# Two sequences of expert products placed inside the last turns of a pipelined tower, one normalisation on another engine, and new places for the steps

## The chip, the cores and the metric

One core of one Trainium2 chip runs the whole program. The metric is device time in microseconds; three runs of the kernel before took 1190.32, 1190.38 and 1191.15 us, median 1190.38 us. All arithmetic is float32.

## The reference

The reference embeds 32 sequences of 512 tokens (128 features), adds a gated delta-rule attention layer to them, and adds a mixture of eight experts whose routing is a Sinkhorn normalisation followed by a top-64 choice for each expert in each sequence. Cut to what matters here:

```python
h = take(idx2vec, x)                                     # 32 x 512 x 128
h = h + attention(layernorm(h))                          # q,k,v: projection, 4-tap causal conv, silu; delta rule; gated norm; output projection
x2 = layernorm(h)
gate_logits = x2 @ gate_weight                           # 8 experts
gates = sinkhorn(gate_logits, 8 iterations)
vals, idx = top_k(gates over tokens, 512 // 8)           # 64 tokens for each expert
h = h + scatter_set(idx, (x2[idx] @ experts) * vals)     # where experts overlap, the last one stands
```

## The kernel before, in words

A sequence is four chunks (`NC`) of 128 tokens. The tower is a software pipeline of seven stages: fetch, gather, project, product, invert, scan, finish. In turn t, fetch works on sequence t, gather on t-1, and so on to finish on t-6, so 32 sequences take 38 turns. Turn numbers in this document count from 0, and turn t scans sequence t-5. Each engine has its own instruction list with no scheduler behind it: in each turn an engine walks through 13 slots of 64 fine places (`SLOTS`, `FINE`, 832 in all), and a step stands in the order of the fine place given in its `if slot == ...` line. A place is an order within one engine and not a time; engines meet at semaphores alone, and an engine that waits holds back everything behind it.

- *PE* (L521 on): in every turn the inversion of a 128x128 triangular matrix per chunk in six doubling levels (L601 to L633), the scan with its chain over four chunks (L642), and the projections and products of the other stages. Three shared PSUM banks order much of this: `PA[0]` holds the q, k, v and gate projections in turn and then the transposed input, `PA[1]` the chunk products, `PD` the steps of finish.
- *ACT* copies out of PSUM, silu, exp and log; *DVE* takes the convolution taps (L1057), the norms and the products by element; *POOL* fetches rows by index (`rows`, L408: an index copy and four indirect DMAs) and does inverse roots (`inverse_root`, L403) and products between SBUF operands.
- *Finish* normalises the output of attention, projects it, adds it to `hall`, computes the second layer norm and sends the normalised input `x2` to DRAM for the expert part, and its logits to DRAM for the Sinkhorn part. The second norm is `norm_stats`, `norm_aggr`, `norm_var` on DVE, `inverse_root` into `rs2` on POOL (place 690), and `normalize` (L1025): four DVE instructions, one a chunk, that subtract the mean and multiply by `rs2` (L1238, place 754). PE then transposes x2 (L688) and multiplies by the gate weights (L692).
- *The routing* of sequences 0 to 15 (half 0) runs inside turns 22 to 35, as k = 0 to 13 (`solve_part`): k 0 to 5 the Sinkhorn iterations, k 6 to 9 one round each of the top-64 search (`top_round`, L1294: one MAX8 and one MATCH_REPLACE8), k 10 and 11 two rounds each, k 12 and 13 the weights `wt`. In the Sinkhorn turns PE waits in `solve_read` (L765) at the start of slots 3, 5, 7 and 9 until DVE has read the sums out of a bank that PE is about to write.
- *The expert part* comes after turn 37. For each of 128 chunks PE multiplies x2 (loaded back into `kT`, here called `xb`) by all eight experts' weights into two banks (L832, 128x512 each, two passes each); DVE adds four experts into `acc` (L1415), ACT scales the other four into `part` (L1009: `Kd` or `gate`, by turns), POOL adds them up and writes `ob` (L507 to L518), SyncE stores it. Three pairs of banks are used in rotation (`RUN`). The routing of sequences 16 to 31 (half 1) runs among these chunks, from chunk 1 to chunk 57; chunk 64 is the first that needs its result.

The lines that set the start of the expert part:

```python
for n in range(SEQS):                                          # PE, after pipeline(pe, iteration)
    pe.wait_ge(batch_in[n % RING], 16 * (n // RING + 1))
    for c in range(NC):
        u = n * NC + c
        if before(u) is not None:
            pe.wait_ge(acc_e[3], before(u) + 1)                # L827: DVE is done with this pair of banks
            pe.wait_ge(part_ready, before(u) + 1)              # ACT too
```

Of the kernel before, what the change touches and what calls it, by code (L numbers as in the profile page):

```python
# [38 lines left out]
NC = TOKENS // CHUNK  # L39
# [6 lines left out]
RING = 4  # L46
# [9 lines left out]
RUN = 3  # L56
PE_BANK = 512
# [39 lines left out]
def tower(nc, ids_d, table_d, weights_d, consts_d, out_d, x2_d, logit_d):  # L97
# [7 lines left out]
    with ctx:  # L105
# [106 lines left out]
        part = (Kd, gate)  # L212
# [32 lines left out]
        def half(odd, a):  # L245
# [21 lines left out]
            oproj_p h2_ready ln2_stats ln2_aggr ln2_var ln2_rstd x2_ready x2_tp x2T_ready logit_p lg_ready""".split()  # L267
# [66 lines left out]

        def before(g):

            return max((o for o in range(g) if slot_of(o) == slot_of(g)), default=None)
# [8 lines left out]
        def _(sp_):  # L346
# [7 lines left out]
            def iteration(k, fetch, gather, project, product, invert, scan, finish):  # L354
                if k is not None and k >= STAGES + 5:
                    q = k - STAGES - 5
                    sp_.wait_ge(s["O_ready"], SEQS - RING + q + 1)
                    load(q)
# [39 lines left out]
        def _(pool):  # L398
# [24 lines left out]
            def fetch_part(slot, n, q, j):  # L423
                if slot == 1:
                    rows(n, q, j)

            def gather_part(slot, n, q, j):
                if slot == 65:
                    inverse_root(rs1[:, :], ve1[:, :], n, s["ln_var"], s["ln_rstd"])
                if slot == 434:  # L430
# [5 lines left out]
                if slot == 449:  # L436
# [5 lines left out]
            def project_part(slot, n, q, j):  # L442
                if slot == 577:
# [5 lines left out]
            def product_part(slot, n, q, j):  # L449
                if slot == 513:  # L450
# [3 lines left out]
                if slot == 514:  # L454
# [4 lines left out]
                if slot == 562:  # L459
                    inverse_root(rss[:, :], ss[:, :], n, s["ss_ready"], s["rss_ready"])  # L460
                if slot == 641:
# [7 lines left out]
                if slot == 642:  # L469
# [6 lines left out]
                if slot == 643:  # L476
# [30 lines left out]
            for n in range(SEQS):  # L507
                p = n % 2
                pool.wait_ge(part_ready, n * NC + NC)
                pool.tensor_tensor(sums[:, 0], part[p][:, 0], part[p][:, 1], ALU.add)  # L510
                pool.tensor_tensor(sums[:, 1], part[p][:, 2], part[p][:, 3], ALU.add).then_inc(sum_ab, 1)
# [4 lines left out]
                if n >= 2:  # L516
                    pool.wait_ge(out_stored[p], 16 * (n // 2))
                pool.tensor_tensor(ob[:, p], acc[:, p], sums[:, 2], ALU.add).then_inc(out_ready, 1)  # L518

        @block.tensor  # L520
        def _(pe):  # L521
# [11 lines left out]
            def gather_part(slot, n, q, j):  # L533
                if slot == 754:
# [6 lines left out]
            def project_part(slot, n, q, j):  # L541
                if slot == 1:
                    pe.wait_ge(s["xT_ready"], n + 1)
                    pe.matmul(PA[0][:, :], w[:, W_Q:W_Q + D], xT[:, :], start=True, stop=True).then_inc(proj_p["q"], 1)  # L544
                if slot == 257:
                    pe.wait_ge(tap["q"][TAPS - 1], n + 1)
                    pe.matmul(PA[0][:, :], w[:, W_K:W_K + D], xT[:, :], start=True, stop=True).then_inc(proj_p["k"], 1)  # L547
                if slot == 449:
                    pe.wait_ge(tap["k"][TAPS - 1], n + 1)
                    pe.matmul(PA[0][:, :], w[:, W_V:W_V + D], xT[:, :], start=True, stop=True).then_inc(proj_p["v"], 1)  # L550
                if slot == 641:
# [9 lines left out]
            def product_part(slot, n, q, j):  # L561
                if slot == 2:
# [5 lines left out]
                if slot == 114:  # L568
# [5 lines left out]
                if slot == 129:  # L574
# [5 lines left out]
                if slot == 193:  # L580
# [4 lines left out]
                if slot == 513:  # L585
# [4 lines left out]
                if slot == 818:  # L590
# [4 lines left out]
                if slot == 820:  # L595
# [72 lines left out]
            def finish_part(slot, n, q, j):  # L668
                p = q % 2
                if slot == 321:  # L670
# [7 lines left out]
                if slot == 385:  # L678
# [4 lines left out]
                if slot == 819:  # L683
# [6 lines left out]
                if slot == 821:  # L690
# [90 lines left out]

            pe.wait_ge(wo_ready, 1)
# [24 lines left out]
            def solve_between(u):  # L807

                n, c = divmod(u, NC)
                if u == 4:  # L810
                    pe.wait_ge(s["lg_ready"], SEQS)
                    turn(1, 0)
                if 5 <= u < 5 + 2 * (SINKHORN - 1):
                    (col_sums if (u - 5) % 2 else row_sums)(1, (u - 5) // 2)
                if u == 5 + 2 * (SINKHORN - 1):
                    last_rows(1, 0)
                if u == 55:
                    higher(1, 0)
                if u == 57:
                    turn_back(1, 0)  # L820

            for n in range(SEQS):
                pe.wait_ge(batch_in[n % RING], 16 * (n // RING + 1))
                for c in range(NC):
                    u = n * NC + c
                    if before(u) is not None:
                        pe.wait_ge(acc_e[3], before(u) + 1)  # L827
                        pe.wait_ge(part_ready, before(u) + 1)
# [641 lines left out]
```

## Time and profile before

| | |
|---|---|
| median of three runs | 1190.38 us |
| the profiled execution | 1191.57 us |
| its span (first to last instruction) | 1189.7 us |
| PE busy | 1059.8 us (89%) |
| DVE busy | 922.4 us (78%) |
| ACT busy | 772.4 us (65%) |
| POOL busy | 719.3 us (60%) |
| mean granted clock of TensorE | 0.98 |

All stretches below are in microseconds from the start of the span. The tower runs up to about 936.7, the expert part from there to 1185. An engine's busy time is a union of its instructions; a chain of waits follows the last instruction back through what released it.

### The profile page before, as it was taken

To read this page: it belongs to the slowest core of one execution; us is meant where nothing else is said; L and a number is where in the kernel's file an instruction comes from. 1 tells how busy PE (TensorE), PEld (TensorE's weight loads), DVE (VectorE), ACT (ScalarE), POOL (GpSimd) and SP (SyncE) were. 2 spreads that over 40 slices of the span, in tenths; PEclk is the share of its full clock that TensorE was granted. 3 is DMA by queue.
4 is the path that set the end of the run, shared out by engine and by line. 5 is a ranking of instruction groups with operands and counts; after the bars stand their busy time and mean duration, and the time that the engine had idled before them with its cause. 6 is when DMAs were issued, how large, how long until landed. Compare 5 with 4: busy or idle time off the path is not lost.

```text
span 1189.7 us, 21753 instructions
## 1 busy us (share of the span) xinstructions
PE 1059.8 (89%) x6396; PEld 786.9 (66%) x6396; DVE 922.4 (78%) x3386; ACT 772.4 (65%) x2053; POOL 719.3 (60%) x837
## 2 busy tenths in 40 slices
PE   1689999999999999988998899999786799999996
PEld 0468888788887887877777677787664363444442
DVE  2568998899998998987887799898743467776665
ACT  1367778777777777776666677777643345666664
POOL 6566676776777766764555566654321245667776
PEclk9989999999999999999999999999998799999999
DMA  3000000100001000010000001100000111222221
GB/s 111 18 25 21 29 29 29 55 28 27 27 27 54 27 27 29 28 42 24 28 29 28 28 28 33 51 19 11 19 19 28 36 54 55 75 66 88 72 71 44
DMA packets 36137, 45.79 MB, mean 38 GB/s; under 512 B 4432, under 2 KB 20944, under 8 KB 36048
## 3 DMA queue, kind: packets, MB, share of 16 engines
q1 hardware_dynamic: 31952, 36.33, 9.3%
q0 software_dynamic: 4096, 8.40, 2.5%
q8 instruction: 41, 0.67, 0.2%
q14 instruction: 48, 0.39, 0.1%
HBM read 19.02 MB, written 17.30 MB: 31 GB/s over the span
## 4 chain that ended last, share of the span: by engine, by line
PE 55%; DVE 24%; ACT 12%; issue 7%; POOL 2%; DMA 0%; ACTq 0%; DVEq 0%; POOLq 0%
PE bank L832 16%; PE bank L621 5%; PE bank L631 4%; DVE vT L1057 3%; PE bank L692 3%; PE bank L544 3%; ACT L865 2%; DVE st L1036 2%; PE bank L547 2%; PE bank L583 2%; DVE Kd L1179 2%; PE bank L598 2%; DVE x L1029 2%; DVE Ym L1193 2%; ACT vT L850 2%
## 5 line engine op out<-in xcount | busy, mean ns | idle before, releaser
L832 PE MATMUL bank<-w,kT 128*128 128x512 f32 x512 | 228.3, 599 | 3.8 <-DVE PT L1415 3.8
L832 PEld LDWEIGHTS bank<-w,kT 128*128 128x128 f32 x512 | 95.0, 190 | 125.1 <-issue 106.9
L920 ACT ACTIVATE T<-bank 128x512 f32<-128x512 f32 x192 | 114.4, 596 | 80.0 <-PE bank L631 76.3
L419 POOL DMA_INDIRECT h_in<-table_dram,idx x128 | 125.9, 983 | 57.6 <-issue 31.1
L621 PE MATMUL bank<-T,Bo 128*128 128x128 f32 x768 | 125.8, 287 | 23.0 <-DVE r_tok L1278 6.2
L631 PE MATMUL bank<-Ym,Ro 128*128 128x128 f32 x768 | 127.7, 289 | 19.8 <-DVE Ym L1193 16.0
L631 PEld LDWEIGHTS bank<-Ym,Ro 128*128 128x128 f32 x768 | 101.2, 191 | 51.8 <-ACT Ro L928 18.3
L621 PEld LDWEIGHTS bank<-T,Bo 128*128 128x128 f32 x768 | 103.6, 193 | 41.2 <-ACT T L920 17.0
L928 ACT ACTIVATE Ro<-bank 128x256 f32<-128x256 f32 x192 | 73.0, 380 | 82.0 <-PE bank L624 79.0
L457 POOL TENSOR_TENSOR Ec<-earg,cj 128x512 f32<-128x512 f32 x32 | 33.3, 1040 | 140.9 <-DVE cj L1154 140.9
L1415 DVE SCALAR_TENSOR_TENSOR PT<-bank,wt,PT 128x128 f32<-128x128 f32 x384 | 110.7, 340 | 0.1
L406 POOL TENSOR_TENSOR rs<-ve,minus_half 128x4 f32<-128x4 f32 x64 | 66.6, 1040 | 72.9 <-DVE ve L1050 71.5
L1009 ACT ACTIVATE Kd<-bank,wt 128x128 f32<-128x128 f32 x256 | 73.0, 368 | 49.7 <-PE bank L832 49.7
L1193 DVE TENSOR_TENSOR Ym<-bank,cst 128x256 f32<-128x256 f32 x192 | 80.3, 418 | 32.1 <-PE bank L621 31.2
L1009 ACT ACTIVATE gate<-bank,wt 128x128 f32<-128x128 f32 x256 | 73.0, 368 | 48.2 <-PE bank L832 48.2
L1415 DVE SCALAR_TENSOR_TENSOR PT<-bank,wt,hall 128x128 f32<-128x128 f32 x128 | 44.6, 349 | 75.0 <-PE bank L832 74.4
L406 POOL TENSOR_TENSOR rstd<-ms,minus_half 128x4 f32<-128x4 f32 x32 | 32.5, 1014 | 83.3 <-DVE ms L1217 83.2
L1057 DVE SCALAR_TENSOR_TENSOR vT<-bank,w,vT 128x511 f32<-128x511 f32 (+2 forms) x96 | 71.4, 744 | 11.8 <-ACT vT L850 11.4
L1057 DVE SCALAR_TENSOR_TENSOR qT<-bank,w,qT 128x511 f32<-128x511 f32 (+2 forms) x96 | 71.2, 742 | 4.4 <-ACT qT L850 4.3
L1057 DVE SCALAR_TENSOR_TENSOR kT<-bank,w,kT 128x511 f32<-128x511 f32 (+2 forms) x96 | 70.9, 739 | 4.5 <-ACT kT L850 4.4
L624 PE MATMUL bank<-cst,T 128*128 128x128 f32 x384 | 73.8, 274 | 0.0
L481 POOL COPY Bo<-Braw 128x256 f32<-128x256 f32 x192 | 67.9, 398 | 0.0
(199 smaller groups left out, 2857.7 us busy)
## 6 DMA issues: line engine op xcount, KB each, us to landing
hall<-h_in SPq DMA_DIRECT2D x32, 256.0 KB, 2.4
x_dram<-x2T SPq DMA_DIRECT2D x32, 256.0 KB, 2.0
kT<-x_dram SPq DMA_DIRECT2D x32, 256.0 KB, 2.7
out_dram<-qg SPq DMA_DIRECT2D x32, 256.0 KB, 2.3
h_in<-table_dram,idx POOLq DMA_INDIRECT x128
w<-weights_dram SPq DMA_DIRECT2D x1, 844.5 KB, 4.4
cst<-consts_dram SPq DMA_DIRECT2D x1, 768.0 KB, 6.2
logit_dram<-lg SPq DMA_DIRECT2D x32, 16.0 KB
```

The costliest lines, as they stand in the source:

```text
L406: pool.tensor_tensor(dst, src, minus_half[:, :], ALU.pow).then_inc(dst_ready, 1)
L419: pool.indirect_dma_start(out=h_in[:, p, c, :], out_offset=None, in_=table_d, in_offset=bass.IndirectOffsetOnAxis(ap=idx[:, p, c:c + 1], a ...
L621: mm = pe.matmul(PY[:, cols(a)], Bo[:, q % 2, l, a], half(0, a), start=True, stop=True)
L624: mm = pe.transpose(PO[:, cols(a)], half(1, a), ident)
L631: mm = pe.matmul(blocks(PT_[:, 2 * D * a:2 * D * (a + 1)], l, 0), Ro[:, a], Ym[:, a], start=False, stop=True, skip_group_check=True)
L832: mm = pe.matmul(bank[2 * slot_of(u) + h][:, :], xb[:, n % RING, c * D:c * D + D], w[:, W_EXP + PE_BANK * h:W_EXP + PE_BANK * (h + 1)], st ...
L920: a = act.activation(T[:, :, :].rearrange("p (t a) (h w) -> p t (a h) w", t=2, w=LEVELS[l]), halves(PT_[:, :], l), ACT.Copy)
L928: act.activation(Ro[:, :, :], chunks(PO[:, 0:2 * D]), ACT.Copy).then_inc(r_ready, 1)
L1009: a = act.activation(part[p][:, e, c], bank[2 * slot_of(u) + 1][:, e * D:e * D + D], ACT.Copy, scale=wt[:, n, c, 4 + e:5 + e])
L1057: dve.scalar_tensor_tensor(out=dst[:, i:], in0=PA[0][:, 0:TOKENS - i], scalar=w[:, at:at + 1], in1=dst[:, i:], op0=ALU.mult, op1=ALU.add). ...
L1193: dve.tensor_tensor(Ym[:, :, :], chunks(PY[:, 0:2 * D]), cst[:, at:at + D].unsqueeze(1).broadcast_to([D, 2, D]), ALU.mult).then_inc(ym_rea ...
L1415: dve.scalar_tensor_tensor(out=acc[:, p, c], in0=bank[2 * slot_of(u)][:, e * D:e * D + D], scalar=wt[:, n, c, e:e + 1], in1=acc[:, p, c] i ...
```

## The change

Three things are changed together.

1. *Early chunks.* The first eight chunks of the expert part (sequences 0 and 1) move into the last two turns: `EARLY` puts chunks 0 and 1 behind slots 4 and 8 of turn 36 and chunks 2 to 7 behind slots 1, 2, 4, 7, 8 and 9 of turn 37, on PE (`products`), ACT (`parts`) and DVE (`chunk`). The parts of sequence 0 go to a free buffer (`spare`). The main loop starts with chunk 8, and the routing of half 1 is counted from there, with its top-64 rounds every third chunk where it was every fourth. POOL's sums stay behind the whole tower.
2. *The second normalised input on POOL.* The four instructions of `normalize` leave DVE; POOL gets two of 128x512: `x2 = hall - mean` at place 562 and `x2 = x2 * rs2` at place 705.
3. *New places* for nearly all steps of project, product, gather and finish on all four engines. Among them: POOL's row fetch goes from 1 to 129 and thereby behind the `Bo` copies, PE's k and v projections go from 257 and 449 to 193 and 385, DVE's statistics of the second norm from 578 to 434, DVE's `Braw` from 449 to 577, ACT's copy of the transposed input from 707 to 818.

The diff, cut (`...` where lines are left out; of the moved steps a part is shown):

```diff
+EARLY = ((4, 8), (1, 2, 4, 7, 8, 9))
+FIRST = sum(len(e) for e in EARLY)
...
+        def early(k, slot):
+
+            at = EARLY[k - STAGES - 7] if k >= STAGES + 7 else ()
+            if slot % FINE == 60 and slot // FINE in at:
+                return at.index(slot // FINE) + (len(EARLY[0]) if k > STAGES + 7 else 0)
+            return None
...
@@ POOL @@
             def fetch_part(slot, n, q, j):
-                if slot == 1:
+                if slot == 129:
                     rows(n, q, j)
 
             def gather_part(slot, n, q, j):
-                if slot == 65:
+                if slot == 258:
                     inverse_root(rs1[:, :], ve1[:, :], n, s["ln_var"], s["ln_rstd"])
...
             def finish_part(slot, n, q, j):
-                if slot == 498:
+                if slot == 257:
                     inverse_root(rstd[:, :], ms1[:, :], n, s["ms1_ready"], s["rstd_ready"])
-                if slot == 690:
+                if slot == 449:
                     inverse_root(rs2[:, :], ve2[:, :], n, s["ln2_var"], s["ln2_rstd"])
+                if slot == 562:
+                    if not (isinstance(n, int) and n == 0):
+                        pool.wait_ge(s["x2_tp"], n)
+                    pool.wait_ge(s["ln2_aggr"], n + 1)
+                    pool.tensor_tensor(x2[:, :, :], hall[:, bass.ds(n, 1)].rearrange("p a c d -> p (a c) d"),
+                                       mv2[:, :, 0:1].broadcast_to([D, NC, D]), ALU.subtract).then_inc(s["x2_centered"], 1)
+                if slot == 705:
+                    pool.wait_ge(s["x2_centered"], n + 1)
+                    pool.wait_ge(s["ln2_rstd"], n + 1)
+                    pool.tensor_tensor(x2[:, :, :], x2[:, :, :], rs2[:, :].unsqueeze(2).broadcast_to([D, NC, D]),
+                                       ALU.mult).then_inc(s["x2_ready"], 1)
...
@@ PE @@
+            def products(u):
+
+                n, c = divmod(u, NC)
+                if c == 0:
+                    pe.wait_ge(batch_in[n % RING], 16 * (n // RING + 1))
...
+                if before(u) is not None:
+                    pe.wait_ge(acc_e[3], before(u) + 1)
+                    pe.wait_ge(part_ready, before(u) + 1)
...
+                    if k is not None and early(k, slot) is not None:
+                        products(early(k, slot))
...
+            for u in range(FIRST, SEQS * NC):
+                products(u)
+                solve_between(u - FIRST)
...
@@ DVE @@
-                if slot == 3:
+                if slot == 243:
                     norm_var(mv1, ve1, n, s["ln_aggr"], s["ln_var"])
...
-                if slot == 449:
+                if slot == 577:
                     dve.wait_ge(s["cj_ready"], n + 1)
                     dve.wait_ge(s["E_ready"], n + 1)
...
-                if slot == 578:
+                if slot == 434:
                     dve.wait_ge(s["h2_ready"], n + 1)
                     dve.sem_inc(passed, 1)
                     norm_stats(h, st2, s["ln2_stats"])
...
-                if slot == 754:
-                    normalize(h, mv2, rs2, x2, n, s["ln2_rstd"], s["x2_ready"])
...
+                if 20 <= v < 20 + 3 * (TOP // 8) and v % 3 == 2:
+                    top_round(1, (v - 20) // 3)
...
+                    if k is not None and early(k, slot - 3) is not None:
+                        chunk(early(k, slot - 3))
```

## Rows read from the trace of the kernel before

**Rows 1.** The page: busy time of each engine, and the granted clock in 40 slices.
```profile
PE 1059.8 (89%) x6396; PEld 786.9 (66%) x6396; DVE 922.4 (78%) x3386; ACT 772.4 (65%) x2053; POOL 719.3 (60%) x837
...
PEclk9989999999999999999999999999998799999999
```

**Rows 2.** Timeline, ACT: the scan's output copy ends turns 8, 16, 24, 25, 30 and 31.
```profile
184.03 0.60 ACT L942 ACTIVATE O<-bank 128x512 f32<-128x512 f32 x1
...
382.36 0.60 ACT L942 ACTIVATE O<-bank 128x512 f32<-128x512 f32 x1
...
597.40 0.61 ACT L942 ACTIVATE O<-bank 128x512 f32<-128x512 f32 x1
...
628.24 0.61 ACT L942 ACTIVATE O<-bank 128x512 f32<-128x512 f32 x1
...
769.17 0.60 ACT L942 ACTIVATE O<-bank 128x512 f32<-128x512 f32 x1
...
795.05 0.60 ACT L942 ACTIVATE O<-bank 128x512 f32<-128x512 f32 x1
```

**Rows 3.** Busy time by stretch: its length, PE, PEld, DVE, ACT, POOL, clock, DMA.
```profile
184.00:382.40 198.40, 193.12 (x1409) 161.09 (x1408) 179.98 (x681) 154.53 (x386) 139.43 (x177) 1.00 0.10 33
900.60:920.10 19.50, 13.44 (x56) 9.17 (x56) 6.47 (x25) 5.14 (x17) 2.01 (x2) 0.77 0.11 37
920.10:936.70 16.60, 6.15 (x20) 3.32 (x19) 4.53 (x19) 2.95 (x11) 2.01 (x2) 0.50 0.11 34
1070.00:1170.00 100.00, 100.00 (x234) 44.07 (x233) 65.33 (x232) 66.17 (x232) 72.43 (x59) 1.00 0.24 74
```

**Rows 4.** Chain of waits in 382 to 432: start, length, engine, line.
```profile
384.09 0.86 PE bank L544 x2
...
404.30 0.86 DVE x L1029 x3
```

**Rows 5.** Waits of POOL in one steady turn (407.7 to 432.4): total, times, longest.
```profile
POOL Ec L457 <- DVE cj L1154: 3.5, 1, 3.5
...
POOL rstd L406 <- DVE ms L1217: 1.4, 1, 1.4
...
POOL h_in L419 <- issue: 1.2, 4, 0.3
...
POOL h_in L419 <- POOL idx L415: 0.8, 1, 0.8
...
POOL rs L406 <- DVE ve L1050: 0.4, 1, 0.4
```

**Rows 6.** Groups by line, whole run: busy us, mean ns | idle before them.
```profile
L1029 DVE TENSOR_SCALAR x<-hall,mv,rs 128x128 f32<-128x128 f32 (+1 forms) x128 | 35.7, 346 | 2.6 <-POOL rs L406 2.4
L439 POOL TENSOR_TENSOR xn<-xn,rs 128x512 f32<-128x512 f32 x32 | 33.3, 1039 | 2.5
...
L1297 DVE MAX8 top<-work2a 128x8 f32<-128x512 f32 x7 | 4.8, 685 | 0.0
...
L1299 DVE MATCH_REPLACE8 work2a<-top,work2a 128x512 f32<-128x512 f32 x7 | 4.7, 676 | 0.0
```

**Rows 7.** Timeline, DVE: four products of two SBUF operands, in two turns.
```profile
415.91 1.81 DVE L1222 SCALAR_TENSOR_TENSOR on<-O,rstd,gate 128x128 f32<-128x128 f32 x4
...
905.14 1.14 DVE L1222 SCALAR_TENSOR_TENSOR on<-O,rstd,gate 128x128 f32<-128x128 f32 x4 [0.68 <-POOL rstd L406]
```

**Rows 8.** Waits in two Sinkhorn turns (597 to 659): total, times, longest.
```profile
PEld bank L621 <- DVE r_tok L1278: 4.1, 4, 1.3
```

**Rows 9.** Chain of waits at the end of the last turn and in the first products.
```profile
930.87 1.02 POOL rs L406
...
931.91 1.13 DVE x L1029 x4
...
934.89 1.87 PE bank L692 x2
936.76 8.51 PE bank L832 x17
```

More of the change, by code:

```diff
@@ L211, in tower, with part @@
         acc = PT[:, 0:2, :, :]
-        part = (Kd, gate)
+        spare = free[:, 2 * TOKENS:6 * TOKENS].rearrange("p (e c d) -> p e c d", e=4, d=D)
+        def part(n):
+            return spare if n == 0 else Kd if n % 2 else gate
         sums = Vn[:, 0:3, :, :]
@@ L945, in finish_part @@
                 p = q % 2
-                if slot == 130:
+                if slot == 65:
                     act.wait_ge(s["O_ready"], n + 1)
@@ L975, in solve_part, with parts @@
                         turned(0, a)
+            def parts(u):
+                n, c = divmod(u, NC)
+                if u == 0:
+                    act.wait_ge(wt_ready[0], PARTS[0])
+                if u == SEQS // 2 * NC:
+                    act.wait_ge(wt_ready[1], PARTS[1])
+                if n == 1 and c == 0:
+                    act.wait_ge(s_p, SEQS * NC)
+                if n == 2 and c == 0:
+                    act.wait_ge(s["on_ready"], SEQS)
+                if n >= 2 and c == 0:
+                    act.wait_ge(sum_ab, n - 1)
+                act.wait_ge(y_chunk, u + 1)
+                for e in range(4):
+                    a = act.activation(part(n)[:, e, c], bank[2 * slot_of(u) + 1][:, e * D:e * D + D], ACT.Copy,
+                                       scale=wt[:, n, c, 4 + e:5 + e])
+                a.then_inc(part_ready, 1)
             def iteration(k, fetch, gather, project, product, invert, scan, finish):
@@ L994, in iteration @@
                         solve_part(slot, k)
+                    if k is not None and early(k, slot - 3) is not None:
+                        parts(early(k, slot - 3))
             pipeline(act, iteration)
-            act.wait_ge(wt_ready[0], PARTS[0])
-            for n in range(SEQS):
-                p = n % 2
-                if n >= 2:
-                    act.wait_ge(sum_ab, n - 1)
-                for c in range(NC):
-                    u = n * NC + c
-                    if u == SEQS // 2 * NC:
-                        act.wait_ge(wt_ready[1], PARTS[1])
-                    act.wait_ge(y_chunk, u + 1)
-                    for e in range(4):
-                        a = act.activation(part[p][:, e, c], bank[2 * slot_of(u) + 1][:, e * D:e * D + D], ACT.Copy,
-                                           scale=wt[:, n, c, 4 + e:5 + e])
-                    a.then_inc(part_ready, 1)
-                    if u == 4:
-                        turned(1, 0)
+            for u in range(FIRST, SEQS * NC):
+                parts(u)
+                if u == FIRST + 4:
+                    turned(1, 0)
         @block.vector
@@ L1214, in finish_part @@
                 p = q % 2
-                if slot == 132:
+                if slot == 114:
                     dve.wait_ge(s["o_sq"], n + 1)
@@ new lines, in chunk @@
+            def chunk(u):
+                n, c = divmod(u, NC)
+                if u == 0:
+                    dve.wait_ge(wt_ready[0], PARTS[0])
+                    dve.wait_ge(s["O_ready"], SEQS - 2)
+                dve.wait_ge(y_chunk, u + 1)
+                if n >= 2 and c == 0:
+                    dve.wait_ge(out_ready, n - 1)
+                expert(u, 0)
+                if u:
+                    expert(u - 1, 2)
+                expert(u, 1)
+                if u >= FIRST:
+                    solve_between(u - FIRST)
+                if u:
+                    expert(u - 1, 3)
+                if u >= FIRST:
+                    solve_after(u - FIRST)
```

303 lines of the change are left out of this document (146 added, 157 removed).

## The prediction

> **What bounds the kernel now.** I read the page first, then the timeline for the length of the turns, then busy time by stretch, then the chain of waits inside one turn. The page [rows 1] has no single full engine: PE 89%, DVE 78%, and a clock that is down in two slices alone, those of the end of the tower. So the kernel has to be cut into stages. A plain full turn takes (382.36 - 184.03)/8 = 24.79 us [rows 2]; there are 17 of them (turns 5 to 21). A Sinkhorn turn takes 628.24 - 597.40 = 30.8 us (k 0 to 5, six turns), one with a top-64 round 795.05 - 769.17 = 25.88 us (four).
>
> In the plain turn PE's weight loads alone take 161.09/8 = 20.1 us [rows 3]. They follow each other without a gap nearly everywhere; only behind the four 512-wide products PE streams on, 0.86 us for two passes [rows 4] whose loads take 0.3, so 0.56 more each. That is 22.4 us of PE that no order of steps takes away, and 2.4 us of a turn in which PE waits. DVE is busy 179.98/8 = 22.5 us. The chain of waits runs through PE in the first half of a turn and through DVE in the last third, where the four x2 instructions stand in it, one quarter of the way (404.04) and three (404.30 on, 0.86 us) [rows 4]. So PE and DVE set the turn together, and the page's shares don't show it.
>
> How much a turn owes to DVE can be read off. A top round puts 0.69 + 0.68 = 1.36 us on DVE [rows 6] and nothing on PE, and those turns are 25.88 - 24.79 = 1.09 us longer [rows 2]: 0.8 us of turn for each us of DVE.
>
> The last two turns are another stage: PE is busy 13.44 of 19.5 us and 6.15 of 16.6, at a granted clock of 0.77 and 0.50, that is 1.2 GHz through all of the last one [rows 3]. They are one chain of latencies. The expert part behind them is the opposite: PE 100.0 of 100 us with 234 passes recorded, 0.427 us each, 1.71 us a chunk [rows 3].
>
> **The change part by part.** The sum is made on the profiled execution, 1191.6 us (span 1189.7 and 1.9 around it). The median of the runs is 1.2 us below it, so 1.2 comes off at the end.
>
> *Early chunks.* Eight chunks leave the main loop: 8 x 1.71 = 13.7 us. The loop's first 17 passes take 8.51 us [rows 9] where 17 x 0.427 = 7.3 would do, since the first ones run at 1.2 GHz after the sparse turn; if the loop starts behind other products, 1.2 us of that goes too. The cover is the idle time of PE, 6.1 + 10.4 = 16.5 us, against 13.7 needed. It isn't free: PE, DVE and ACT take their chunk in order, so chunk 3 on DVE (place 191) stands ahead of `on` (242), and chunk 4 on PE stands between the transposes of `on` and the output projection. I count the lateness of the steps behind: about 1.9 us for `on`, 1.1 for the projection, and in turn 36 about 1.4 and 1.1 in the scan's chain (a product of 1.71 us where PE had waits of 0.4 to 0.6). Also x2 on POOL is longer here: after the statistics stood rs 1.02 and x 1.13 [rows 9]; now the inverse root, the subtraction and the product stand in one queue, 1.02 + 2 x 1.04 [rows 6], 0.95 us more in each of the two turns. Together +7.4. Against it stands the clock: a logit product that takes 1.87 us [rows 9] should take about 1.0, and of the 6.15 us of the last turn half, 3.1, come back at 2.4 GHz, of turn 36 some 2; and the statistics of turn 36 no longer wait behind the scan's W for c = 3, which I put at 2. So -7.1. I set the two turns at 0, bounds -4 and +4. POOL's sums for sequence 0 start only after its last x2 and take four steps; chunk 8 on DVE waits for them: +0.9. The part: -13.7 - 1.2 + 0.9 = **-14.0**, bounds -18 and -10.
>
> *x2 on POOL.* In every turn with finish DVE loses 35.7/32 = 1.12 us [rows 6], at 0.8 a gain of 0.9 us. POOL gets two steps of 128x512; `xn` is the same form, 1.04 us each [rows 6], 2.08 us a turn. Is there room? POOL is busy 139.43/8 = 17.4 us [rows 3]; 1.2 + 0.8 us of its gaps belong to the row fetch itself and stay, 3.5 + 1.4 + 0.4 = 5.3 us are waits for DVE [rows 5]. 17.4 + 2.0 + 5.3 = 24.7 is the turn. With x2 the queue is 21.5 us without any wait for DVE. Of such waits one must stay: the root for the first norm (258) now waits for `ve` (243 on DVE), which stands behind `on`, which itself needs POOL's `rstd` (257): 1.14 [rows 7] and 0.3 around it, 1.4 us. That makes 22.9 us, and the waits for silu(q), `cj` and `ve` of finish, which stand later now, I put at 0 to 1.2. So POOL's own loop takes 23 to 24 us: beside PE's 22.4 it becomes a second bound of the plain turn, just under today's 24.79.
>
> `on` (four products of two SBUF operands) took 1.81 us where a POOL step ran beside its start and 1.14 where POOL was idle [rows 7]: the two hold each other up. In the new order POOL waits for `ve` while `on` runs, so this 0.7 is not paid; but `kdec`, `zabs`, `knorm` and the steps of g, small and of two SBUF operands, fall beside POOL's x2, R0 and Bo, and may wait for them; they are near the end of the turn's chain. I take 0.3 us for that, bounds 0 and 1.4 (two meetings of 0.7). The Trainium skill, "Perfetto Trace Analysis", section "Optimizing Scalar/DVE Operations", says that the two engines share a read port of SBUF, so that moving operations between them might not help. The rows agree that there is a lock; by that rule the x2 part of the sum would be 0 instead of a gain of 0.6.
>
> *New places.* No instruction is added by them. In a plain turn the k and v projections move up by a slot on PE (a thirteenth of a turn, 1.9 us), so `PA[0]` comes free earlier and the taps, which held the gate projection (559) in the last third, get slack; `Braw` moves back to where the x2 steps stood, with the product behind it; the index fetch goes behind `Bo`, which the next turn's first level needs. What that takes from PE's 2.4 us of waits hangs on many small places, and I count nothing beyond the 0.9 of x2, less 0.3: **-0.6** a plain turn, bounds 0 (the gain is lost in waits) and -1.3: 17 x -0.6 = -10.2.
>
> Sinkhorn turns: PE waits for DVE's sums, 4.1/2 = 2 us a turn for `r_tok` alone [rows 8]; what is taken off DVE comes off nearly whole, though one more tap now stands ahead of the second point and `h` ahead of the third. -0.8 each, bounds 0 and -1.5: 6 x -0.8 = -4.8. Turns with a top round (place 688): DVE now waits there for the later product of `Braw`, so the 1.36 us fall partly into a gap: -1.1 each, bounds 0 and -1.6: 4 x -1.1 = -4.4. The two turns with two rounds: -0.6 each, -1.2. Turns 34 and 35, and the filling of the pipeline: 0, within 2.
>
> Top rounds of half 1 every third chunk: three chunks on PE are 5.1 us, more than DVE's share with one round, as with four: 0.
>
> *Sum:* -14.0 - 10.2 - 4.8 - 4.4 - 1.2 = -34.6; 1191.6 - 34.6 = 1157.0, less 1.2: **1156 us**.
>
> **The rivals.**
> 1. *The turns get no shorter.* POOL's lock gives back what DVE loses: two meetings of 0.7 us make 1.4, more than 1.12. For it: `on` at 1.81 [rows 7]. Against: the places keep the longest such step away from POOL. Only the early chunks count: 1190.4 - 14 = 1176 us.
> 2. *The clock stays at 1.2 GHz in the last turn.* A pass then takes about 0.87 us instead of 0.43 (the logit's two passes take 1.87 [rows 9]), six chunks 21 us, and PE's 6.15 beside them: 27 us instead of 16.6. For it: the clock there is 0.50 now [rows 3]. Against: the main loop's first 17 passes lose 1.2 us in all, three passes at half speed, and chunks 2 and 3 are eight passes on end. +10: 1166 us.
> 3. *POOL's queue becomes the turn, slower than before.* The waits for DVE don't shrink to fit. If all 5.3 us [rows 5] stay, a plain turn is 21.5 + 5.3 = 26.8, 2.1 longer than 24.7; 17 of those, and four top-round turns at +1, are +39.7, with -14.0 and the Sinkhorn turns' -4.8 it comes to +21: 1211 us. It decides from waits of 3.2 us on, and the total turns slower at about 3.7. For it: POOL's row fetch now stands directly ahead of `rstd`, which `on` needs. Against: `rstd` waited 1.4 us for its input and xn's steps went ahead of it.
> 4. *The new places fill PE.* The plain turn falls to PE's 22.4 and POOL's loop stays under it, the others by as much: 2.2 x 29 + 14 = 78: 1112 us. Against: POOL's 22.9 even without further waits.
>
> **How the numbers follow.** Chances: forecast 0.58 (1138 to 1174 with its terms at their bounds half-way), rival 1 0.18, rival 2 0.10, rival 3 0.10, rival 4 0.04. Predicted 1156. The range reaches from the forecast's low end, 1137, to rival 1 with its early chunks at -12, 1178; outside are rivals 3 and 4 and the edges of the forecast, about 0.2. A change of 0.2% (2.4 us) is about what a measurement of this kernel can tell from none. Faster: 0.58 + 0.18 + 0.10 + 0.04 = 0.90; rival 3 reaches down to waits at which the total is even, of its 0.10 I give 0.02 to the same time and 0.08 to slower.
>
> **What the profile after would show.** Plain turns of about 24.2 us by the scan's output copy; POOL near 20 us busy in them, its waits for DVE down from 5.3 to 2 or 3; no x2 on DVE; turns 36 and 37 together near 36 us with six and two chunks in them and a clock near 1.0; 120 chunks behind them, at 1.71 us where no routing runs. The prediction is wrong if the turns get longer with POOL as the releaser of `on`, `x2_tp` or the first level's `Bo`, or if turn 37 grows past 25 us at 0.50.

## The result and the profile after

The kernel after took **1173.72 us** (median of 1172.75, 1173.72 and 1177.49) against 1190.38: a ratio of 0.9856, 95% interval 0.984 to 0.9871. It is 16.7 us faster, inside the range of 1137 to 1178, but by less than half of the 34 us that was forecast. The profiled execution is the longest of the three, 1177.49 us (span 1175.7).

The page of after, busy time of each engine and the granted clock in 40 slices:

```profile
PE 1050.8 (89%) x6396; PEld 791.4 (67%) x6396; DVE 920.9 (78%) x3258; ACT 779.0 (66%) x2053; POOL 782.1 (67%) x901
...
PEclk9999999999999999999999989999998999999998
```

POOL has 62.8 us more than in [rows 1]. DVE has 128 instructions fewer but only 1.5 us less of busy time, although the x2 steps took 35.7 us [rows 6]: other steps of DVE got longer by nearly as much. The timeline of ACT, the scan's output copy that ends turns 8, 16, 30, 31 and 36 (L989 is L942 of before):

```profile
187.94 0.59 ACT L989 ACTIVATE O<-bank 128x512 f32<-128x512 f32 x1
...
388.61 0.59 ACT L989 ACTIVATE O<-bank 128x512 f32<-128x512 f32 x1
...
776.01 0.59 ACT L989 ACTIVATE O<-bank 128x512 f32<-128x512 f32 x1
...
800.99 0.59 ACT L989 ACTIVATE O<-bank 128x512 f32<-128x512 f32 x1
...
918.16 0.59 ACT L989 ACTIVATE O<-bank 128x512 f32<-128x512 f32 x1
```

A plain turn takes (388.61 - 187.94)/8 = 25.08 us, 0.29 **more** than the 24.79 of [rows 2]; a turn with a top round 24.98, 0.9 less than 25.88. Turn 36 ends at 918.16, in the kernel before at 918.11. So what the later turns won the earlier ones had lost, and the whole gain lies behind turn 36: 1189.7 - 918.1 = 271.6 us before, 1175.7 - 918.2 = 257.5 after, 14.1 less. By the same output copies turn 21 ends at 517.05 where it ended at 507.40: up to there the kernel after is 9.65 us behind, 3.91 of it by the end of turn 8, 1.80 from turn 20 alone.

Busy time by stretch in after (length, PE, PEld, DVE, ACT, POOL, clock, DMA, GB/s): eight plain turns; one of them; the six Sinkhorn turns; turn 36; turn 37 up to the main loop's first chunk.

```profile
187.94:388.61 200.67, 191.53 (x1409) 162.75 (x1408) 181.43 (x649) 157.03 (x386) 154.66 (x193) 1.00 0.10 32
388.61:413.62 25.01, 23.87 (x177) 20.32 (x176) 22.45 (x83) 19.61 (x50) 19.24 (x25) 1.00 0.10 32
...
517.05:700.55 183.50, 164.32 (x1177) 141.57 (x1176) 148.38 (x533) 118.62 (x291) 116.95 (x146) 0.95 0.09 29
...
898.40:918.16 19.76, 15.20 (x63) 9.78 (x62) 6.74 (x27) 7.29 (x26) 4.06 (x4) 0.83 0.09 27
918.16:936.90 18.74, 14.99 (x45) 6.23 (x45) 9.77 (x39) 10.28 (x37) 6.54 (x7) 1.00 0.09 33
```

Two things to see. In the plain turns DVE is busy 181.43/8 = 22.7 us, 0.2 more than in [rows 3], with four instructions a turn fewer (649 for 681). And the last turn, with six chunks of the expert part in it, ran at a granted clock of 1.00 (2.4 GHz), where it was 0.50 (1.2 GHz) in [rows 3]; chunk 8 starts at 936.9, about where chunk 0 did [rows 9].

Where DVE's time went is read from the chain of waits in one plain turn of after (388.6 to 413.6), and the timeline of DVE and POOL at the same place:

```profile
400.43 0.15 DVE ss L1191
400.58 0.61 issue
401.19 0.42 DVE Ym L1240
401.61 0.04 issue
401.65 0.71 PE bank L661 x4
```

```profile
400.43 0.85 DVE L1191 TENSOR_SCALAR ss<-ssk 128x4 f32<-128x4 f32 x1
401.19 0.41 DVE L1240 TENSOR_TENSOR Ym<-bank,cst 128x256 f32<-128x256 f32 x1
...
403.29 0.16 DVE L1194 RECIPROCAL rk<-ss 128x4 f32<-128x4 f32 x1
403.38 0.13 DVE L1197 COPY gam_end<-gam 128x4 f32<-128x4 f32 x1
```

```profile
399.98 1.27 POOL L467 TENSOR_TENSOR qg<-qT,gam 128x512 f32<-128x512 f32 x1
...
402.42 1.04 POOL L462 TENSOR_TENSOR sq<-qT 128x512 f32<-128x512 f32 x1 [0.18 <-ACT qT L912]
```

`ss` (the sums of squares of k, plus 1e-6) is four columns wide and took 0.85 us, of which the chain counts 0.15 as work: it ended at 401.28, POOL's `qg` (q times its decays) at 401.25. Behind it stood Ym, for which PE waits at the head of its slot. In the kernel before `ss` took 0.15 us, at a point where POOL stood idle for 3.5 us, waiting for `cj` [rows 5]:

```profile
394.27 0.15 DVE L1144 TENSOR_SCALAR ss<-ssk 128x4 f32<-128x4 f32 x1
```

In after three POOL steps of 128x512 run there: `qg`, the product that ends `xn` (the normalised input), and `sq` (the squares of q).

### The profile page after: what moved, and what is told of

Read it like the earlier page. It is cut to its first block, busy times and chain, and to the rows that moved or that the text cites. A ratio compares the mean times of both kernels' runs of the same rounds, so it can differ in the third digit from the quotient of the medians.

```text
span 1175.7 us, 21780 instructions
## 1 busy us (share of the span) xinstructions
PE 1050.8 (89%) x6396; PEld 791.4 (67%) x6396; DVE 920.9 (78%) x3258; ACT 779.0 (66%) x2053; POOL 782.1 (67%) x901
## 4 chain that ended last, share of the span: by engine, by line
PE 66%; DVE 13%; ACT 7%; issue 6%; POOL 2%; POOLq 0%; DVEq 0%; ACTq 0%
PE bank L835 16%; PE bank L661 8%; PE bank L651 7%; ACT T L967 3%; PE bank L654 3%; PE bank L722 2%; PE bank L577 2%; PE bank L574 2%; PE bank L613 2%; PE bank L588 2%; PE bank L618 2%; PE bank L580 2%; DVE Braw L1186 2%; ACT on L996 2%; PE bank L680 2%
## 5 line engine op out<-in xcount | busy, mean ns | idle before, releaser
L651 PE MATMUL bank<-T,Bo 128*128 128x128 f32 x768 | 128.3, 290 | 31.8 <-ACT T L967 14.8
L661 PE MATMUL bank<-Ym,Ro 128*128 128x128 f32 x768 | 130.1, 292 | 29.4 <-DVE Ym L1240 17.9
L1039 ACT ACTIVATE gate<-bank,wt 128x128 f32<-128x128 f32 x240 | 68.4, 368 | 46.0 <-PE bank L835 46.0
```

What stands on the lines that cost most here:

```text
L651: mm = pe.matmul(PY[:, cols(a)], Bo[:, q % 2, l, a], half(0, a), start=True, stop=True)
L661: mm = pe.matmul(blocks(PT_[:, 2 * D * a:2 * D * (a + 1)], l, 0), Ro[:, a], Ym[:, a], start=False, stop=True, skip_group_check=True)
L1039: a = act.activation(part(n)[:, e, c], bank[2 * slot_of(u) + 1][:, e * D:e * D + D], ACT.Copy, scale=wt[:, n, c, 4 + e:5 + e])
```

## The experiments

Each ratio is against runs of the kernel before on the same chip. A *rung* is one step of PE's inversion at the head of one of the 13 slots of a turn; between two rungs stand the products that have their places in that slot. The diffs show the lines that matter, `...` for what stands between them, with comments put in.

**1. The early chunks, without and with the new places.** `e1_early_only` has the early chunks and, on every engine, the places of before; x2 stays on DVE.

```diff
 EARLY = ((4, 8), (1, 2, 4, 7, 8, 9))           # kept
...
-                if slot == 434: norm_stats(h, st2, ...)     # all places of after
+                if slot == 578: norm_stats(h, st2, ...)     # all places of before
+                if slot == 754: normalize(h, mv2, rs2, x2, ...)
```

> The early chunks alone: all steps at the places of the kernel before, x2 on DVE as before. Two theories of why plain turns got 0.3 us longer instead of 0.6 shorter. LOCK: DVE's small steps (ss, kdec, knorm, beta) now meet POOL's steps and wait for the SBUF port. PLACES: the new order itself makes PE wait longer at the levels of the inversion. Both expect plain turns of 24.8 us here, as before, and the whole gain to come from the end: 1190.4 - 14 = 1176 us, 1174 to 1179. If it is 1180 or more, the shorter turns 28 to 35 of the changed kernel (-10 us in all) were what paid, not the early chunks.

Measured: 1192.14 us, ratio 0.9997 (0.9988 to 1.0007): no gain at all. Its chain of waits in turn 37:

```profile
929.78 1.01 POOL rstd L421
930.78 11.55 issue
...
942.37 1.02 POOL rs L421
943.41 5.18 DVE x L1073 x4
...
950.45 1.87 PE bank L711 x2
```

DVE's statistics (place 578) stand behind its steps for the early chunks: 11.55 us between `rstd` and `rs`. And x2 takes 5.18 us where it took 1.13 [rows 9], for another reason: POOL's sums of sequence 0, four steps of 1.26 us, began 0.06 us ahead of it, and the last of them ended at 948.50, the last of x2's four at 948.58.

```profile
943.35 1.26 POOL L527 TENSOR_TENSOR Vn<-Bo 128x512 f32<-128x512 f32 x1
...
947.24 1.26 POOL L537 TENSOR_TENSOR qg<-PT,Vn 128x512 f32<-128x512 f32 x1
```

The logit product (L711) starts at 950.45 instead of 934.89, so the loop starts later by about what its eight chunks are worth; 4.05 us of this are x2 beside POOL's sums. The other way round, `e7_no_early` has all that is new but the early chunks:

```diff
-EARLY = ((4, 8), (1, 2, 4, 7, 8, 9))
+EARLY = ((), ())
```

> The kernel after with no chunk inside the tower (the two lists empty, the main loop from chunk 0 on); all new places stay and x2 is on POOL. Theory EARLY (what was gained behind turn 36, 14 us, is the early chunks' and nothing else's): 1186 to 1190 us. Theory PLACES (finish's earlier places alone end the last two turns sooner, and the early chunks only add to it): 1176 to 1182. The plain turns stay at 25.07 by both.

Measured: 1186.99 us, ratio 0.9981 (0.9956 to 1.0006). By the ratios the eight chunks are worth (0.9981 - 0.9856) x 1190.4 = 14.9 us on top of the new places and the move of x2 (10 to 20 by the two intervals), and by e1 nothing without those. Its busy time by stretch, for the six Sinkhorn turns and for turn 37, which ends at 929.90 with the main loop's first chunk:

```profile
516.81:694.52 177.71, 158.34 (x1177) 136.89 (x1176) 148.56 (x532) 118.60 (x292) 116.81 (x145) 0.99 0.09 30
910.30:929.90 19.60, 8.02 (x21) 3.46 (x21) 3.41 (x15) 3.54 (x13) 4.06 (x4) 0.50 0.13 41
```

Without chunks turn 37 runs at 0.50 of the clock and takes 19.60 us; with six of them in it, it ran at 1.00 and took 18.74.

**2. x2 on POOL, on DVE, and nowhere.** `e2_x2_pool_old_places` is e1 with the two POOL steps at the places that fit the old order; `e3_new_places_x2_dve` is the kernel after with `normalize` back on DVE.

```diff
 # e2: POOL                                       # e3: DVE, at a new place
+                if slot == 689: x2 = h - mean    +                if slot == 627: normalize(h, mv2, rs2, x2, ...)
+                if slot == 754: x2 = x2 * rs2
```

> e1 and x2 on POOL, at places 689 and 754 around the inverse root; all other steps at their old places. LOCK says that what hurts is where POOL's steps fall: here the row fetch still lies beside the small steps at the end of a turn, so ss, knorm, beta should stay at 0.16 us each and the turn should gain by DVE's 1.12 us: 0.5 to 0.9 a turn, 1150 to 1162 us. The forecast's rule of 0.8 us of turn per us of DVE says the same. PLACES says nothing of the move and allows this too. If POOL's queue is what binds (two steps of 1.04 ahead of the row fetch and so ahead of rstd), it stays at 1176 or gets longer.

> The changed kernel with x2 back on DVE (four steps behind kdec, place 627), POOL's two steps gone; new places and early chunks stay. LOCK: kdec no longer meets x2 on POOL (0.64 us back), ss still meets qg (0.68 stays), DVE has 1.12 more: plain turns of 25.1 to 25.5 us, 1174 to 1186 us. PLACES: PE's waits at the levels stay and DVE's 1.12 come on top at 0.8: 26 us, 1173.7 + 26 = 1200 us.

Measured: e2 1212.44 us, ratio 1.0178 (1.0156 to 1.02), plain turns 25.67; e3 1228.91, ratio 1.031 (1.0293 to 1.0327), plain turns 26.58, slower than either theory allowed. In e2 DVE is rid of x2 and its small steps are as short as before, yet the turn grows by 0.9 us. What PE waits for in one of its plain turns (line, releaser, total, times, longest):

```profile
PEld bank L718 <- issue: 1.3, 1, 1.3
PE bank L718 <- POOL x L514: 1.0, 1, 1.0
...
PEld bank L722 <- ACT x2T L1005: 0.5, 1, 0.5
```

L718 are the transposes of x2 and L722 the logits: one POOL step of 1.04 us ahead of the root and one behind it, in place of four on DVE in 1.1 us behind the root, end too late for places at the end of the turn, and PE waits 1.0 us for the last. So here the time of the step's path counts and not the load of its engine.

In a plain turn of e3, DVE and then POOL:

```profile
425.35 2.62 DVE L1073 TENSOR_SCALAR x<-hall,mv,rs 128x128 f32 x4
```

```profile
425.48 0.71 POOL L481 TENSOR_SCALAR_AFFINE_SELECT R<-Braw 128x512 f32<-128x512 f32 x1 [1.44 <-DVE Braw L1203]
426.26 1.26 POOL L488 TENSOR_TENSOR R<-R,cst 128x512 f32<-128x512 f32 x1
```

At place 627 the four steps of x2 meet POOL's R and take 2.62 us instead of 1.1, about the 1.50 us by which the turn is longer than in after. At the new places the move to POOL is therefore worth something against this place on DVE. The stretch from the end of turn 36 to the loop's first chunk, with six early chunks in it, shows the same: 30.4 us in e1 (neither change), 27.5 in e2 (x2 on POOL alone), 24.0 in e3 (new places alone, x2 again 4.26 us beside POOL's sums), 18.74 in after.

The next two leave the step out altogether; the router's logits and the experts' products then come from other values.

```diff
-                if slot == 562: x2 = h - mean       # e5: POOL's two steps of after;  e6: normalize of before
-                if slot == 705: x2 = x2 * rs2
...
-                    pe.wait_ge(s["x2_ready"], n + 1)
+                    pe.wait_ge(s["ln2_rstd"], n + 1)
...
-                        mm = pe.transpose(PD[...], x2[:, c], ident)
+                        mm = pe.transpose(PD[...], on[:, c], ident)
```

> The kernel after without the second normalised input: POOL's two steps are left out and TensorE's four transposes read `on` in its place, once rs2 is there, so the router's logits and the experts' products are of other values; everything else stands. It prices x2 on POOL, at the new places, port waits included. Theory PORT (DVE's small steps that wait behind POOL's x2 steps, about 2.1 us a turn by the trace of after, set the turn): plain turns fall from 25.07 to 24.4 or less, kernel 1150 to 1158 us. Theory COVER (the turn is TensorE's rungs with the products that lie between them; neither DVE's nor POOL's x2 is late for anything): the small steps do get short again, but the turn stays at 24.9 to 25.1, kernel 1168 to 1174 us.

> The kernel before without the second normalised input (DVE's four steps of 0.28 us left out, TensorE's transposes read `on` once rs2 is there), at the old places; values of the logits and products are others. It is the most that taking x2 off DVE could bring at the old places. The prediction's rate, 0.8 us of turn for each us taken off DVE: plain turns fall from 24.8 by 0.9 to 23.9, kernel about 1160. Theory COVER (DVE's time in x2 is beside TensorE's rungs): 24.5 to 24.8, kernel 1180 to 1190.

Measured: e5 1174.94 us, ratio 0.9859 (0.9839 to 0.9878), the same as after; e6 1186.85, ratio 0.9958 (0.9943 to 0.9973). The output copies of e5, turns 8 and 16:

```profile
186.94 0.59 ACT L978 ACTIVATE O<-bank 128x512 f32<-128x512 f32 x1
...
387.57 0.59 ACT L978 ACTIVATE O<-bank 128x512 f32<-128x512 f32 x1
```

and of e6, turns 8, 16, 30 and 31:

```profile
183.96 0.61 ACT L942 ACTIVATE O<-bank 128x512 f32<-128x512 f32 x1
...
381.67 0.61 ACT L942 ACTIVATE O<-bank 128x512 f32<-128x512 f32 x1
...
769.27 0.60 ACT L942 ACTIVATE O<-bank 128x512 f32<-128x512 f32 x1
...
795.16 0.60 ACT L942 ACTIVATE O<-bank 128x512 f32<-128x512 f32 x1
```

A plain turn is 25.08 in e5, as in after, though `kdec` (a product of 128x4 on DVE) fell from 0.79 to 0.15 us (medians). In e6 it is 24.71, 0.08 less than 24.79, and a top-round turn 25.89, no less than 25.88. **x2 on DVE cost a plain turn of the kernel before next to nothing**, and x2 on POOL costs one of after nothing.

**3. What makes the plain turn longer.** `e4_ss_no_lock` tried to free `ss` by taking its addend from a column in SBUF.

```diff
-                    dve.tensor_scalar(ss[:, :], ssk[:, :], 1e-6, None, ALU.add)
+                    dve.tensor_scalar(ss[:, :], ssk[:, :], tiny[:, 0:1], None, ALU.add)
```

> The changed kernel with one form changed: ss = ssk + 1e-6 takes its addend from an SBUF column instead of an immediate, as z does, and z ran beside POOL's steps at 0.22 us. LOCK: ss falls from 0.83 to about 0.2 us, the third level's Ym and the third k tap come 0.6 us earlier, plain turns fall by 0.3 to 0.6 us: 1155 to 1165 us. PLACES: the levels wait for something else next, nothing changes: 1172 to 1175 us.

Measured: 1173.43 us, ratio 0.9874 (0.9822 to 0.9925), with `ss` still at 0.85 us: this form waits for POOL too, so nothing was tested. `e9_ss_later` moves `ss` instead, `e10_head_back` two products of PE with their readers, and `e11_three_moves` adds a third move to both.

```diff
 # e9                     # e10                                        # e11: e9, e10 and
-DVE  ss   slot == 307    -PE  Gbc  slot == 50   +PE  Gbc  slot == 114   -PE  kq    slot == 641   +PE  kq    slot == 563
+DVE  ss   slot == 322    -PE  sums slot == 65   +PE  sums slot == 129   -DVE Braw  slot == 577   +DVE Braw  slot == 450
                          -DVE gdiff 50, earg 51; ACT gexp 3
                          +DVE gdiff 66, earg 114; ACT gexp 66
```

> The kernel after with one step of VectorE moved: ss from place 307 to 322, that is behind the fifth rung's Ym in place of ahead of it. In after, ss waits for POOL (0.83 us), Ym is late behind it, and TensorE stands 0.5 us ahead of the sixth rung in every turn. Theory RUNGS (a plain turn is the sum of TensorE's twelve rungs; what stands idle at a rung is lost): plain turns 25.07 to 24.6, kernel after's 1173.7 less about 0.4 x 30 turns, 1160 to 1164. Theory SLIDE (the next rung waits instead, the turn being set elsewhere): 24.95 to 25.1, 1171 to 1175.

> The kernel after with the decays' broadcast and the sums of squares back one rung on TensorE, at the places of before (114 and 129), and their readers with them (VectorE's gdiff 66 and earg 114, ScalarE's gexp 66). In after no product of TensorE lies in the second rung, and the third begins 0.40 us late for ScalarE's T. Theory RUNGS (a rung without a product lasts 1.39 us for its chain of copies, whatever TensorE has to do, so an empty rung costs about 0.4): plain turns 24.6 to 24.7, kernel 1160 to 1164. Theory SLIDE: 25.0 to 25.1, 1171 to 1175.

> The kernel after with the moves of the two kernels before, and the product kq back from rung 10 to rung 8 (563), which is empty in after, with VectorE's Braw ahead of it (577 to 450). Theory RUNGS: three waits of 0.4 to 0.5 us go, plain turns 23.7 to 24.1, the turns of the top rounds 24.0 to 24.6 (VectorE is then busy 22.8 us and more of them), kernel 1135 to 1150. Theory SLIDE: 24.9 to 25.1, 1170 to 1175. If VectorE's queue takes over instead, the turns stop at 24.4 to 24.7: 1155 to 1163.

Measured: e9 1174.97 us, ratio 0.9865 (0.9849 to 0.9882), plain turns 25.06: the wait at the sixth rung went, `ss` met `xn` there (0.59 us), and one of 0.86 us stood at the eighth rung (below). e10 1168.52, ratio 0.9806 (0.9775 to 0.9836), plain turns 24.78. e11 1186.42, ratio 0.9952 (0.9936 to 0.9969), plain turns 25.56.

```profile
401.55 0.52 PEld L661 LDWEIGHTS bank<-Ym,Ro 128*128 128x128 f32 x4 [0.86 <-DVE Ym L1240]
```

e10's output copies, turns 8 and 16:

```profile
184.97 0.59 ACT L989 ACTIVATE O<-bank 128x512 f32<-128x512 f32 x1
...
383.17 0.59 ACT L989 ACTIVATE O<-bank 128x512 f32<-128x512 f32 x1
```

So 0.31 us of the turn are the head: after had put two products into the first two slots and none into the third, where PE's weight load waited 0.43 us for ACT's T. But e9 and e11 spoke against the theory that every idle rung is lost by itself: where DVE's queue is full (the fifth to eighth rung), `ss` moved inside it changes nothing, and with `Braw` (1.1 us) moved into it the turn gets longer. e11 moves `kq` too, and the two were not run apart; in its chain of waits the second norm comes later behind `Braw`, and PE waits 0.6 us for POOL's x2. `e12_ss_folded` takes `ss` out of that stretch without putting it anywhere, and `e13_head_and_ss` adds e10.

```diff
-                    dve.tensor_scalar(ss[:, :], ssk[:, :], 1e-6, None, ALU.add)
-   tensor_tensor_reduce(Braw[:, c], ..., ident, 1.0, 0.0,  ALU.mult, ALU.add, ssk[:, c:c + 1])
+   tensor_tensor_reduce(Braw[:, c], ..., ident, 1.0, 1e-6, ALU.mult, ALU.add, ssk[:, c:c + 1])
```

> The kernel after without the step ss: the 1e-6 that it adds goes into the reduction ahead of it as its start value, and rk, POOL's root and knorm read ssk. This takes the step and its wait for POOL (0.83 us a turn in after, of which 0.15 is work) out of VectorE's fullest stretch, the fourth to eighth rung, without putting it anywhere else. The chain of one turn of after runs through ss, 0.61 us of wait and Ym there. Theory PORT ON THE CHAIN (this one wait is what a plain turn of after lost, the others lie beside TensorE): plain turns 25.07 to 24.4 to 24.6, kernel 1158 to 1163. Theory CROWD (VectorE's queue in that stretch as a whole, of which ss is a small part; the next step waits instead): 24.85 to 25.1, 1168 to 1175.

> The same, and the decays' broadcast and the sums of squares back one rung, as in e10_head_back (which brought 0.32 us a turn). Theory PORT ON THE CHAIN: both gains add, plain turns 24.1 to 24.3, kernel 1150 to 1156. Theory CROWD: no better than e10_head_back, 24.6 to 24.8, 1165 to 1169.

Measured: e12 1174.33 us, ratio 0.9869 (0.9835 to 0.9903), plain turns 25.06; e13 1167.27, ratio 0.9796 (0.9777 to 0.9815), 24.75. The step was gone and the turn as long. Its output copies (turns 8 and 16), then the timeline of DVE and of POOL, show why:

```profile
185.46 0.59 ACT L989 ACTIVATE O<-bank 128x512 f32<-128x512 f32 x1
...
385.93 0.59 ACT L989 ACTIVATE O<-bank 128x512 f32<-128x512 f32 x1
```

```profile
399.85 0.17 DVE L1191 RECIPROCAL rk<-ssk 128x4 f32<-128x4 f32 x1
399.94 0.88 DVE L1194 COPY gam_end<-gam 128x4 f32<-128x4 f32 x1
```

```profile
399.75 1.04 POOL L462 TENSOR_TENSOR sq<-qT 128x512 f32<-128x512 f32 x1 [0.18 <-ACT qT L912]
```

`gam_end` (a copy of the decays at the chunks' ends), 0.13 us in after, now came 0.8 us earlier, met POOL's `sq` and ended with it (400.82 and 400.79). The wait had passed to the next small copy. `e14_sq_late` moves `sq` out of the way, and `e15_sq_late_head` adds e10.

```diff
-POOL sq slot == 435
+POOL sq slot == 819        # behind Bo
```

> The kernel of e12_ss_folded with one step of POOL moved: the squares sq from place 435 to 819, behind Bo, so that POOL stands idle for a microsecond in the seventh rung, where VectorE's gam_end (0.14 us of work) waited 0.73 us until sq was done. Theory PORT (in VectorE's full stretch, rungs 5 to 8, the first step that reads and writes SBUF alone waits until POOL's running step is done, whichever step it is; that is why the turn stayed when ss went): gam_end 0.15 us, TensorE's wait of 0.84 us ahead of the eighth rung shrinks to 0.1 to 0.3, plain turns 25.05 to 24.3 to 24.6, kernel 1152 to 1162. Theory SLIDE (the turn is set elsewhere): gam_end gets short and the turn stays 24.95 to 25.1, 1170 to 1176. A cost that could spoil it: POOL's gathers start 1 us later in the next turn, and with them rstd.

> The same with the head of the turn moved back as in e10_head_back. Theory PORT: both add, plain turns 24.0 to 24.3, kernel 1144 to 1153. Theory SLIDE: as e13_head_and_ss, 24.7 to 24.8, 1165 to 1169.

Measured: e14 1167.16 us, ratio 0.9821 (0.9802 to 0.984), e15 **1153.76 us, ratio 0.9682 (0.9666 to 0.9698)**. In e14 `gam_end` is short and the turns 8 to 16 go from 185.88 to 382.13, 24.53 each; in e15 (third) 24.19:

```profile
396.18 0.14 DVE L1194 COPY gam_end<-gam 128x4 f32<-128x4 f32 x1
```

```profile
185.88 0.59 ACT L989 ACTIVATE O<-bank 128x512 f32<-128x512 f32 x1
...
382.13 0.59 ACT L989 ACTIVATE O<-bank 128x512 f32<-128x512 f32 x1
```

```profile
182.58 0.59 ACT L989 ACTIVATE O<-bank 128x512 f32<-128x512 f32 x1
...
376.09 0.59 ACT L989 ACTIVATE O<-bank 128x512 f32<-128x512 f32 x1
```

One POOL step at another place: 0.53 us of every plain turn against e12. POOL itself was not what held the turn there: behind `sq` it waits for DVE's `cj`, 0.94 us in e12 and 1.42 in e14. The head adds 0.34. In whole-kernel time the move is clear of the spread in e15 against e13, not in e14 against e12, whose intervals overlap. Both kernels still have x2 on POOL, and both have `ss` folded; `sq` moved with `ss` left in was not run.

**4. Old places where they are as good.** `e8_mixed_places` keeps the places of before, and x2 on DVE, through turn 21.

```diff
-                        gather_part(slot, *gather)
+                        (gather_part if k is not None else old_gather_part)(slot, *gather)   # and so for each stage
```

> The kernel after, but all engines keep the old places, and x2 on DVE, through turn 21; from turn 22 on (the turns that carry the first half's Sinkhorn rounds) the new places, x2 on POOL and the early chunks. The turns of before and after side by side say: 2.7 us back in the fill, 0.3 in each of some 15 plain turns (4 us), 1 to 2 in turns 20 and 21; so 1164 to 1168 us. If the two sets of places don't follow on each other (the seam costs a turn's wait), 1170 to 1176.

Measured: 1170.41 us, ratio 0.9818 (0.979 to 0.9847); plain turns 24.79 as before, the top-round turns 24.98 as after. Its gain over after, (0.9856 - 0.9818) x 1190.4 = 4.5 us, is within the two intervals.

## Why the prediction was right or wrong

1. **Early chunks, -14.0.** The sum held: -14.1 behind turn 36, 14.9 by e7. The two last turns, put at 0 between two estimates of 7, came out at +1.5 in turn 36 and +0.1 in turn 37. But the text counted the places as free and the chunks as the gain; they pay in full only with finish's earlier places and x2 on POOL together: what lies behind turn 36 is shorter than before by 2.0 us in e1, 4.0 in e2, 8.6 in e3 and 14.1 in after.
2. **Clock (rival 2).** False: turn 37 is at 1.00.
3. **0.8 us of turn for each us of DVE: the step that failed.** It was taken from the top rounds, a step at place 688 that DVE had no room for, and used for x2 at 754. e6 measured it there: 1.12 us off DVE, 0.08 off the turn, a rate of 0.07; in e3, at place 627, the same steps cost 1.50 us a turn. x2 did stand in the chain of waits [rows 4], but hardly any time behind it was won by taking it away, so another path ended almost as late. Which one was not isolated. The 17 x -0.6 = -10.2 of the plain turns rested on this rate; measured is +0.29 a turn, and +9.65 for all that lies up to turn 21. This is nearly the whole miss: 19.9 of the 20.6 us by which the profile (-14.0) falls short of the sum (-34.6). The other errors (+4.5, +1.0, -6.2 and +1.5 in points 1, 6, 7 and 8) cancel to within 1 us, and that is luck.
4. **The lock, 0.3 with bounds 0 and 1.4.** The mechanism was right, size 0.53 (e14 against e12), the place wrong. The prediction looked for it in x2's neighbours (`kdec`, `zabs`, `knorm`): they did get longer, by 0.64 us for `kdec` alone, and that cost nothing (e5; `zabs` and `knorm` stay at 0.30 and 0.42 us there, so theirs is not priced). What cost was `sq` beside `gam_end` in DVE's full stretch (e14), where the new places had put it; `qg` and `xn` beside `ss` hold DVE up in the same way (0.85 and 0.59 us), without a price of their own. Rival 1, which gave 1176, came nearest in time, and for half of its reason. The Trainium skill, "SBUF — State Buffer", section "Who interferes with whom", names copies and tensor_scalar among the DVE operations that can take both ports, and says that the second to issue is fully blocked until the first is done. The trace agrees: TENSOR_SCALAR `ss` and COPY `gam_end` end 0.03 us behind POOL's step, while RECIPROCAL `rk` takes 0.17 us beside a running `sq` (399.85 in e12, above).
5. **New places at nothing.** Wrong by 0.31 us a plain turn for the head alone (e10), beside the lock's 0.53. With both put right the plain turn is 24.19 (e15), 0.6 under the 24.79 of before, so the rest of the change does gain; which place it is, and whether the folded `ss` has a part in it, is open. Open is also why the turns up to turn 8 take 3.91 us longer together and turn 20 1.80.
6. **Sinkhorn turns, -4.8.** In this execution -0.3 (183.78 us before, at a clock of 0.98; 183.50 after, at 0.95), in e7, which has the same places there, 177.71 at 0.99: -6.1. The clock takes the rest: PE is busy 164.32 us there in after and 158.34 in e7, with the same products. It was at 1.2 GHz for more of these turns, in which PE waits for the routing's sums, in one execution than in another of nearly the same code (e5: 181.21 us at 0.96). Times of one kernel spread by more than this between executions (1170.97 to 1184.68 in e4).
7. **Top-round turns, -4.4.** -3.4, right in size. The part that x2 was to bring is not there: e6 leaves them at 25.89, so it is the places that make room for the rounds. The prediction named `Braw`'s; but e11 has `Braw` back at 450, and there, too, such a turn (25.37) is no longer than a plain one, so which place it is stays open.
8. **Turns 32 to 35**, put at -1.2 for the first two and 0 for the last two, gave -2.9 and -4.5 us.
9. **POOL's queue (rival 3).** False, though its sign was there: POOL's waits for DVE in the plain turn are 3.8 us (2.5 for the variances, 1.0 for `cj`, 0.3 for `ms`), above the 3.2 at which the text let it decide, and the turn did get longer. But e5 takes two steps of 1.04 us out of that queue and the turn stays at 25.08: the queue follows the turn and does not set it.

## What to carry to other kernels

A rate of "so much turn for each us off an engine" holds for the place at which it was read and for no other; price a step that is to be moved by leaving it out, and a step that is added by who is queued behind it. Where two engines hold each other up, look for the wait in the stretch in which the waiting engine has no gap: there most of it is paid (0.53 of 0.74 us here), and taking away the step that waits can only pass the wait to the next one, so move the step that it waits *for*. A gain at the end of a pipeline may need several changes of which none alone brings it in full.

## What was not expected of the hardware

A copy or tensor_scalar of 128x4 on DVE that takes 0.13 to 0.15 us alone took 0.85 to 0.88 when it met a running POOL step of 1.0 to 1.3 us, whether its addend was a constant or a column in SBUF; a reciprocal of the same size beside the same POOL step took 0.17 (e12). Four tensor_scalars of 128x128, 1.13 us alone, took 5.18 beside four POOL steps of 1.26 (e1). And a chain of latencies got 0.86 us shorter by having six chunks of dense products put into it: turn 37 took 19.60 us at a granted clock of 0.50 without them (e7) and 18.74 at 1.00 with them. Turn 36, with two chunks, got longer instead: 17.67 and 19.76 us.
